# A Mamba layer whose GpSimd multiplies three of sixteen scanned states by C

**Profiler page.** One profiled execution on the slowest core, in us unless ns is written; L12 is line 12 of the kernel. 1 busy time (PEld: TensorE's weight loads), 2 busy tenths in 40 slices (PEclk: granted clock), 3 DMA queues, 4 the chain that ended last, 5 costly groups with the idle time before them and its releaser, 6 DMA issues. The chain is left out here.

```text
span 710.0 us, 10097 instructions; the slowest of 8 cores (705.3 to 710.0 us)
## 1 busy us (share of the span) xinstructions
PE 620.3 (87%) x3307; PEld 401.5 (57%) x3307; DVE 508.7 (72%) x838; ACT 439.5 (62%) x1059; POOL 398.2 (56%) x376
## 2 busy tenths in 40 slices
PE   5899999889888987789999969888988789899977
PEld 3577787323233332467788646656666456666655
DVE  2887877589967998488798676658665447565655
ACT  4477777575527552647777656854585646754765
POOL 1579998267705773258999744555453044514532
PEclk9899999888999799999999999989999999999999
DMA  6920000200000000300000050000000000000000
GB/s 158 334 69 0 1 2 0 81 0 1 1 0 0 0 1 0 120 1 0 2 1 0 1 211 28 1 2 0 1 2 2 19 1 1 3 1 0 2 2 16
DMA packets 4308, 18.92 MB, mean 27 GB/s; under 512 B 1312, under 2 KB 1952, under 8 KB 2848
## 3 DMA queue, kind: packets, MB, share of 16 engines
q1 hardware_dynamic: 4256, 18.27, 7.9%
HBM read 18.01 MB, written 0.26 MB: 26 GB/s over the span
## 5 line engine op out<-in xcount | busy, mean ns | idle before, releaser
L583 POOL TENSOR_TENSOR hlm<-hm,hhm 128x512 fp32r<-128x512 f32 x90 | 123.4, 1371 | 2.7 <-ACT hhm L540 2.6
L533 ACT ACTIVATE sgm<-banks 128x512 f32<-128x512 f32 x92 | 54.9, 597 | 51.4 <-PE banks L458 51.2
L917 POOL TENSOR_TENSOR dBu_mamba<-dtu_mamba,Bs_mamba 128x1024 f32<-128x1024 f32 x30 | 70.4, 2350 | 25.0 <-ACT Bs_mamba L817 22.0
L454 PE MATMUL banks<-xhm,wghm 128*128 128x512 f32 x184 | 75.8, 412 | 9.1 <-DVEq L308 6.8
L312 DVE TENSOR_TENSOR gum<-banks,sgm 128x512 f32<-128x512 f32 x88 | 60.6, 688 | 25.4 <-ACT sgm L533 25.0
L458 PE MATMUL banks<-xlm,wghm 128*128 128x512 f32 x184 | 74.6, 405 | 0.0
L455 PE MATMUL banks<-xhm,wglm 128*128 128x512 f32 x184 | 74.1, 403 | 0.0
L932 DVE TENSOR_TENSOR_SCAN hs_mamba<-banks,dBu_mamba 128x1024 f32<-128x1024 f32 x32 | 72.9, 2282 | 0.6 <-ACT banks L836 0.4
L777 PE MATMUL banks<-ffn_raw,ident 128*128 128x512 f32 x128 | 70.1, 677 | 0.0
L320 DVE TENSOR_TENSOR hm<-banks,gum 128x512 f32<-128x512 f32 x88 | 59.7, 682 | 8.2 <-POOL hlm L583 5.5
L540 ACT ACTIVATE hhm<-hm 128x512 fp32r<-128x512 f32 x92 | 57.5, 625 | 9.7 <-DVE hm L320 7.0
(11 more groups left out here) (266 smaller groups left out, 1532.3 us busy)
## 6 DMA issues: line engine op xcount, KB each, us to landing
expert_raw<-in_experts SPq DMA_DIRECT2D x7, 1152.0 KB, 15.8
ffn_raw<-in_ffn SPq DMA_DIRECT2D x2, 2069.0 KB, 8.3
rot<-in_consts SPq DMA_DIRECT2D x2, 1024.0 KB, 6.8
mamba_w<-in_mamba SPq DMA_DIRECT2D x2, 696.0 KB, 6.5
expert_raw<-in_experts SPq DMA_DIRECT2D x2, 192.0 KB, 4.5
expert_raw<-in_experts SPq DMA_DIRECT2D x1, 384.0 KB, 5.9
cell_w<-in_cell SPq DMA_DIRECT2D x1, 321.5 KB, 2.8
X<-in_x SPq DMA_DIRECT2D x1, 256.0 KB, 2.6
```

The source lines that it names most:

```text
L454: pe.matmul(ps[:, bank, :], lhsT=wgh[:, s, at:at + P], rhs=xh[:, :], start=True, stop=False)
L533: act.activation(sg[:, q % 2, :], ps[:, 2 + q % 2, :], ACT.Silu).then_inc(silu.sem, 1)
L583: pool.tensor_tensor(hl[:, j % RING, :], h[:, j % HRING, :], hh[:, j % RING, :].bitcast(F32), ALU.subtract).then_inc(low.sem, 1)
L917: pool.tensor_tensor(dBu[:, slot, :, :], dtu[:, :, :], Bs[:, slot, :].unsqueeze(1).to_broadcast([P, HALF, T]), ALU.mult).then_inc(driven.s ...
```

**Timings so far.**

- time of 3 runs, us: 710.62, 748.22, 715.34; median 715.34
- profiled execution, us: 711.8, its span on the slowest core 710.0
- spans of the 8 cores, us: 705.3 to 710.0
- busy over the span: PE 620.3 (87%), DVE 508.7 (72%), ACT 439.5 (62%), POOL 398.2 (56%)
- state loop of layer 0, 149 to 208 us: DVE 55.62, PE 50.11, POOL 34.84, ACT 26.73 us busy of 59.00
- state loop of layer 1, 228 to 284 us: DVE 53.74, PE 47.10, POOL 34.35, ACT 26.35 us busy of 56.00

**Task.**

```python
xc, z = split(x @ in_w)                     # 256 inner channels, 16 states
u = silu(causal_conv4(xc) + conv_b)
dt, B, C = split(u @ xp_w)
dt = softplus(dt @ dt_w + dt_b);  A = -exp(A_log)
h_t = exp(dt_t * A) * h_(t-1) + (dt_t * u_t) * B_t     # for each of the 16 states
y_t = sum over the states of h_t * C_t
x = x + layer_norm((y + u * D) * silu(z) @ out_w)
```

**Modification.** For states 3, 7 and 11 of each layer the product with C moves from VectorE to GpSimd. GpSimd is not given the PSUM bank: ScalarE first copies the spread row of C into an SBUF tile `Cs` of 128x512 (one buffer), after the decays of the next state and ahead of its copy of B. GpSimd does the product of state p just before it drives state p+3. VectorE leaves it out. TensorE adds state p after state p+1, and spreads C of state p+1 once the copy has been taken. Waits on "state read" now go to one of two semaphores.

```diff
+POOL_STATES = (3, 7, 11)
+READ_ORDER = [0, 1, 2, 4, 3, 5, 6, 8, 7, 9, 10, 12, 11, 13, 14, 15]
...
+        Cs = sb("Cs", [P, T])
...
                 def spread_c(n):
 
-                    if n:
-                        pe.wait_ge(read.sem, read.at(n))
+                    if n - 1 in POOL_STATES:
+                        pe.wait_ge(ccopy.sem, ccopy.at(pool_states(n - 1)))
+                    elif n:
+                        wait_read(pe, n - 1)
...
+                for n in range(DS):
+                    if n + 4 < DS:
+                        spread_b(n + 4)
+                    if n + 1 < DS:
+                        spread_c(n + 1)
+                    if n not in POOL_STATES:
+                        add_state(n)
+                    if n - 1 in POOL_STATES:
+                        add_state(n - 1)
...
+                def copy_c(n):
+
+                    act.wait_ge(ccast.sem, ccast.at(n + 1))
+                    if n > POOL_STATES[0]:
+                        act.wait_ge(pool_read.sem, pool_read.at(pool_states(n) - 1))
+                    act.activation(Cs[:, :], ps[:, C_AT, :], ACT.Copy).then_inc(ccopy.sem, 1)
+
                 for n in range(DS):
                     decays(n)
+                    if n - 1 in POOL_STATES:
+                        copy_c(n - 1)
                     if n + 2 < DS:
                         copy_b(n + 2)
...
+                def read_state(n):
+
+                    slot = n % MAMBA_RING
+                    pool.wait_ge(ccopy.sem, ccopy.at(pool_states(n)))
+                    pool.wait_ge(scanned.sem, scanned.at(n + 1))
+                    pool.wait_ge(ysum.sem, ysum.at(READ_ORDER.index(n - MAMBA_RING) + 1))
+                    pool.tensor_tensor(hc[:, slot, :, :], hs[:, slot, :, :],
+                                       Cs[:, :].unsqueeze(1).to_broadcast([P, HALF, T]),
+                                       ALU.mult).then_inc(pool_read.sem, 1)
...
                     pool.wait_ge(bcopy.sem, bcopy.at(n))
+                    if n - MAMBA_RING in POOL_STATES:
+                        read_state(n - MAMBA_RING)
...
                     if n + 1 < DS:
                         scan(n + 1)
-                    read_state(n)
+                    if n not in POOL_STATES:
+                        read_state(n)
```

More of the change, by code:

```diff
@@ L690, in mamba_layer @@
         scanned = pr.step("scanned", DS)
-        read = pr.step("m_state_read", DS + 1)
+        read = pr.step("m_state_read", DS + 1 - len(POOL_STATES))
+        pool_read = pr.step("m_state_read_by_pool", len(POOL_STATES))
+        ccopy = pr.step("m_c_copied", len(POOL_STATES))
         ysum = pr.step("m_y_summed", DS - 1)
@@ L701, in mamba_layer, with pool_states, wait_read @@
         done = pr.step("done", PIECES)
+        def pool_states(n):
+            return sum(p <= n for p in POOL_STATES)
+        def wait_read(engine, n):
+            if n in POOL_STATES:
+                engine.wait_ge(pool_read.sem, pool_read.at(pool_states(n)))
+            else:
+                engine.wait_ge(read.sem, read.at(n + 1 - pool_states(n)))
         with nc.Block() as block:
@@ L764, in _, with add_state @@
                 spread_b(3)
[L765 to L772, removed]
+                def add_state(n):
+                    wait_read(pe, n)
                     for f in range(HALF):
                         if n == DS - 1 and f:
-                            pe.wait_ge(read.sem, read.at(n + 2))
+                            pe.wait_ge(read.sem, read.at(n + 2 - len(POOL_STATES)))
                         mm = pe.matmul(ps[:, Y + f, :], lhsT=pr.ident[:, :], rhs=hc[:, n % MAMBA_RING, f, :], start=False,
@@ L930, in scan @@
                     if n >= MAMBA_RING:
-                        dve.wait_ge(read.sem, read.at(n + 1 - MAMBA_RING))
+                        wait_read(dve, n - MAMBA_RING)
                     dve.tensor_tensor_scan(hs[:, slot, :, :].rearrange("p h t -> p (h t)"),
@@ L942, in read_state @@
                     if n >= MAMBA_RING:
-                        dve.wait_ge(ysum.sem, ysum.at(n + 1 - MAMBA_RING))
+                        dve.wait_ge(ysum.sem, ysum.at(READ_ORDER.index(n - MAMBA_RING) + 1))
                     if n == DS - 1:
@@ L1018, in mamba_layer @@
                      bc_high, bc_low, dtp, absd, expd, lnd, dtd, dtud, bcast, ccast, bcopy, decay, driven_first, driven,
-                     scanned, read, ysum, ydone, gated, outp, squared, var, logged, inv, scaled, done):
+                     scanned, read, pool_read, ccopy, ysum, ydone, gated, outp, squared, var, logged, inv, scaled, done):
             step.end()
```

**After the run.** Change in run time: +1.6%.

The changed kernel takes 725.42 us (median of 4 runs, 722.31 to 726.32) where the kernel before takes 715.37 us. The ratio is 1.0155, with a 95% interval of 1.0093 to 1.0217: slower by about 11 us by the ratio, and 725.42 us lies outside the predicted range. Ratios leave out executions in which some cores had a disturbed, lower clock (the 748.22 us of before is one); medians keep them. The profiled execution has a span of 723.1 us, against 710.0 us before.

What follows compares the result with a forecast made beforehand. The prediction took VectorE to bound the state loops; of 6.6 us offered, waits on other engines left between 1 us gained and 1.5 us lost. With earlier runs at 710.6 to 715.3 us, it forecast 713.5 us, range 708 to 720.

Steps and rivals of the forecast that it cites:

- VectorE is the limit, and the offer is 1.1 us at each of six states: State loops: without its product a state takes some 2.2 us on VectorE, offering about 1.1 us each, 6.6 us in all.
- ScalarE and GpSimd eat the offer: State loops: ScalarE's copies delay the next scan, 0.2 us gained instead of 1.1; GpSimd's late product takes the rest.
- TensorE comes late by 0.1 to 0.3 us at states 7 and 11: Around those states TensorE adds two states in a row, 1.98 us each, ahead of the next spreads; that loss at each.
- The sum's own end of 1.5 us lost: Whole kernel: the worse end of the summed gains and losses, which ran from 1 us gained to 1.5 us lost.
- The strongest way to a slower end, 719 us: Pool states: GpSimd's product and late spreads feed back to the next, a microsecond at each of six; about 719 us.

Runs made afterwards that it cites:

- both edits: The changed kernel with TensorE's adds in natural order and ScalarE's copy of C and GpSimd's product later; 718.84 us, 1.0051 of the kernel before.

**Why the prediction was wrong.**

**The main cause.** The change made TensorE idle for 2.3 to 3.2 us in each group of four states, because the add of a pool state (3, 7 or 11, which GpSimd multiplies) was placed behind the next state's, which VectorE had not produced yet. During or behind that wait TensorE's granted clock fell to 0.50 (1.2 GHz) from 1.00, and the two adds that then stood in a row took 5.0 to 6.3 us instead of 3.7. The next spread of C, the matmul that copies C's row to all partitions, stood behind them, and VectorE, the limit of the loop, waited up to 2.05 us for it. With nine matmuls of zeros in the wait, and nothing else changed, the clock held, the adds took 3.70 us, and the two loops took 108.5 us where the change took 119.5 and the kernel before 106.8; the kernel's time was 0.9985 of the kernel before, with an interval of 0.9928 to 1.0041, against 1.0155 for the change.

**VectorE is the limit, and the offer is 1.1 us at each of six states.** Right. Scans stood 3.31 us apart before, and two scans with no product between them and no wait start 2.2 us apart.

**ScalarE and GpSimd eat the offer.** Right, and near in size. The prediction had the scan behind the dropped product start about 3.1 us after its predecessor, held up by ScalarE's copies ahead of its decays, and the scan after it gain nothing, held up by GpSimd's product ahead of its driven input. With the adds in their natural order, where the clock holds, these are 2.98 us (3.32 before) and, for two scans together, 6.59 us (6.63 before); the decays and the driven input ended 0.04 and 0.09 us ahead of the two scans, and four states take 13.22 us against 13.24. The kernel took 0.9961 of the time before (0.9912 to 1.0010), the "no change" that was forecast. So that forecast fits a kernel with another order of adds on TensorE, and not the one that it was made for.

**TensorE comes late by 0.1 to 0.3 us at states 7 and 11.** This step failed. It priced two adds at 1.98 us each, which is their length at 2.4 GHz, and never asked what TensorE does ahead of them: the wait for VectorE's next product, and the clock, stand nowhere in the prediction. The trace put in its place, in the first loop: VectorE waited 0.72 us for the spread of C behind state 3, where the forecast had put nothing, 1.87 us behind state 7, and 0.52 and 1.12 us behind state 11, plus 0.31 us twice for the decays that come behind a late copy of B. That is 4.85 us, against 0.2 to 0.6 in the forecast. The first pool state cost more than the others too: its scan waited 1.78 us for the decays, against 1.01 behind states 7 and 11. The sum's own end of 1.5 us lost is also more than its terms give: 0.3 us at each of four states is 1.2 us.

**The strongest way to a slower end, 719 us.** It had late spreads, which came, but half the size: 1 us at each of six pool states, where the loops lost 12.7 us, 2.1 at each. That the delay of one pool state fed the next is not shown, and no cause was named that could make the loss large. The granted clock was in the trace of before, 0.66 in the first quarter of the loop and 1.00 from then on: a lower level was there to fall to, and it wasn't asked what kept it away.

**A second cost.** Moving ScalarE's copy of C and GpSimd's product to later points, with TensorE's order as in the change, took the wait for the decays from 1.01 to 0.28 us at states 7 and 11. Half of the loss in the loops went (6.0 us left of 12.7), and the kernel was still slower than before (1.0060, 1.0009 to 1.0111), with the clock at 0.71 to 0.89 in quarters of the loop. So the copy and the product add to the loss while TensorE is late; with the clock held or the adds in natural order they were in place and the kernel was level.

**In-order waiting.** With the adds in natural order and also the copy and the product later, the loops took 113.4 us against 106.8 before, and the kernel 1.0051 (1.0000 to 1.0101): the add of the pool state then waited 1.67 us for GpSimd, at the head of TensorE's queue, and the spread of C that VectorE needed waited behind it. The Trainium skill ("PSUM — Partial Sum Buffer", Engine vs sequencer instructions) says that matmuls start and complete in program order. The trace agrees: the spread was computed at 171.63 us, after the add that began at 168.68, though the product that freed its bank had ended at 168.51.

**What to carry to other kernels.**

When work moves off an engine, look at what the other engines do in the new gaps, TensorE above all: a wait of 2.3 us on an engine that isn't the limit lowered its clock, and the burst behind the wait, priced from rows at full clock, took 1.3 to 1.7 times as long (5.0 to 6.3 us for 3.7) and reached the engine that is the limit. Put work that is ready into the wait (here the add in its natural order, or, failing that, matmuls of zeros), and keep what the limiting engine waits for ahead of bursts and of anything whose input comes late (argued from the waits; no run here moved the spread). A product saved on the limiting engine is worth only what the chain that feeds its next instruction allows: here 0.04 us of 1.1.

**What the runs showed of the hardware.**

- TensorE's granted clock fell from 1.00 to 0.50 around idle times of 2.27, 2.28 and 3.23 us in the changed kernel: in that order, as work began again, within the wait, and as work began again. With both edits it fell 0.8 us after the work behind a wait of 1.67 us had begun. In the kernel before, where TensorE waited at most 0.9 us for VectorE after the first quarter of the loop, and with the adds in natural order, where it waited at most 1.2 us, it stayed at 1.00 in that part of the loop.
- Matmuls of zeros (9 in 2.12 us), put into that wait, held the clock: 1.00 in the quarter shown, with the two adds behind them at 3.70 us.
- At half clock a spread over 512 columns took 0.79 us against 0.49 to 0.50, and the two adds 6.14 us against 3.70, less than double since part of the burst ran after the clock had come back.
- GpSimd multiplied 128x1024 fp32 elements in 2.36 us with C in SBUF, as long as its product with B (2.35 us), and VectorE's scans beside it kept 2.28 to 2.29 us.
